# The routed mixture joined batch by batch to the cross attention's program, and the second head's output products spread between the halves of the next queries

**Profiler page.** How to read it: one execution, slowest core, us unless ns; L and a number is a source line. 1 busy time by engine, 2 the same in 40 slices (tenths; PEclk the granted TensorE clock), 3 DMA queues, 4 the chain that set the end, 5 groups by cost and what they waited for, 6 DMA issues and landing times. The chain is left out here.

```text
span 2543.8 us, 38038 instructions
## 1 busy us (share of the span) xinstructions
PE 2398.7 (94%) x11280; PEld 1766.3 (69%) x11280; DVE 1731.7 (68%) x3680; ACT 1188.6 (47%) x2330; POOL 156.3 (6%) x263
## 2 busy tenths in 40 slices
PE   7899998799999899999989999999999999998779
PEld 6555556577777688655557777777777777776457
DVE  6577877778877664667656666666667666666643
ACT  3477756333333432577745444444444444444321
POOL 0000000100000000000030010101010000100100
PEclk9999999899999999999999999999999999999789
DMA  5622201000000135433211000000000000000101
GB/s 167 194 71 72 75 25 43 1 1 0 0 0 1 54 126 165 132 97 92 72 35 66 5 17 4 16 4 16 4 16 11 9 12 8 12 0 0 43 1 66
DMA packets 71914, 110.40 MB, mean 43 GB/s; under 512 B 14266, under 2 KB 25274, under 8 KB 71194
## 3 DMA queue, kind: packets, MB, share of 16 engines
q1 hardware_dynamic: 71834, 109.38, 14.2%
HBM read 75.26 MB, written 34.08 MB: 43 GB/s over the span
## 5 line engine op out<-in xcount | busy, mean ns | idle before, releaser
L3159 DVE SCALAR_TENSOR_TENSOR x_res<-xa_out_bank,xa_den,x_res 128x512 f32 (+1 forms) x256 | 191.4, 748 | 157.9 <-PE xa_out_bank L2706 157.9
L3030 ACT ACTIVATE xa_pT_hi<-xa_t_bank 128x512 fp32r<-128x512 f32 x256 | 149.5, 597 | 125.5 <-PE xa_t_bank L2874 125.5
L501 DVE TENSOR_REDUCE l1s_mx<-l1s_max_bank 128x1 f32<-128x512 f32 x256 | 156.5, 682 | 68.8 <-PE l1s_max_bank L359 68.7
L3041 ACT ACTIVATE xa_prob<-xa_prob,xa_nmax 128x512 f32<-128x512 f32 x256 | 182.7, 716 | 29.7 <-DVE xa_nmax L3126 29.7
L2706 PE MATMUL xa_out_bank<-xa_o_w,xa_o_hi 128*128 128x512 f32 x512 | 173.4, 420 | 22.4 <-DVE x_res L3159 20.7
L3108 DVE TENSOR_TENSOR xa_pT_lo<-xa_t_bank,xa_pT_hi 128x512 fp32r<-128x512 f32 x256 | 175.7, 687 | 22.0 <-ACT xa_pT_hi L3030 17.9
L501 DVE TENSOR_REDUCE l0s_mx<-l0s_max_bank 128x1 f32<-128x512 f32 x256 | 156.7, 682 | 46.3 <-PE l0s_max_bank L359 46.2
L3126 DVE CUSTOM_DVE_ANT_0 xa_prob<-xa_s_bank,xa_mask_bias 128x512 f32<-128x512 f32 x256 | 171.1, 687 | 22.7 <-PE xa_s_bank L2706 11.2
L2166 DVE SCALAR_TENSOR_TENSOR ffn_yT<-ffn_y,ffn_ysc,ffn_yT 128x512 f32<-128x512 f32 x176 | 129.6, 746 | 46.8 <-PE ffn_y L1912 46.7
L2874 PE MATMUL xa_t_bank<-ident,xa_prob 128*128 128x128 f32 x1024 | 150.0, 274 | 0.1
L2874 PEld LDWEIGHTS xa_t_bank<-ident,xa_prob 128*128 128x128 f32 x1024 | 120.2, 140 | 39.7 <-issue 18.3
(11 more groups left out here) (475 smaller groups left out, 5794.5 us busy)
## 6 DMA issues: line engine op xcount, KB each, us to landing
l0s_q<-l_q SPq DMA_DIRECT2D x96, 128.0 KB, 2.4
l1s_q<-l_q SPq DMA_DIRECT2D x96, 128.0 KB, 3.0
l1s_k<-l_k SPq DMA_DIRECT2D x96, 128.0 KB, 3.2
l0s_k<-l_k SPq DMA_DIRECT2D x96, 64.0 KB, 2.4
x_res<-in_x_dram SPq DMA_DIRECT2D x4, 1024.0 KB, 9.9
l_q<-l_q_hi SPq DMA_DIRECT2D x16, 256.0 KB, 2.6
l_q<-l_q_lo SPq DMA_DIRECT2D x16, 256.0 KB, 3.2
l_q<-l_hi SPq DMA_DIRECT2D x16, 256.0 KB, 2.1
```

Of the source, the lines that this page charges most:

```text
L501: dve.tensor_reduce(self.mx[:, j // QT, j % QT:j % QT + 1], self.max_bank[j % 3][:], AX.X, ALU.max)\
L3030: act.activation(pT_hi[:, kt % (QT - 1), :], t_bank[kt % 2][:], ACT.Copy).then_inc(pT_hi_done, 1)
L3041: act.activation(prob[:, q, :], prob[:, q, :], ACT.Exp, bias=nmax[:, q:q + 1], scale=-1.0, accum_out=den[:, r, 0, q:q + 1]).then_inc(exp_d ...
L3159: dve.scalar_tensor_tensor(xt, out_bank[:], den[:, r, 2, q:q + 1], xt, ALU.mult, ALU.add)\
```

**Starting point.**

- time, median of 3: 2545.8 us
- profiled execution, its own time: 2545.78 us
- span of its trace: 2543.8 us
- granted TensorE clock, mean: 0.974
- TensorE products busy: 2398.7 us (94%)
- VectorE busy: 1731.7 us (68%)
- ScalarE busy: 1188.6 us (47%)
- GpSimd busy: 156.3 us (6%)

**Computes.**

```python
def _L1_xattn_ref(text_hidden, vision_tokens, vision_mask, Wq, Wk, Wv, Wo):
    # 16 heads of 128, 8 key-value heads
    ...
    scores = jnp.einsum('bhtd,bhsd->bhts', q, k) / scale
    scores = jnp.where(mask, scores, -jnp.inf)
    attn = jax.nn.softmax(scores, axis=-1)
    out = jnp.einsum('bhts,bhsd->bhtd', attn, v)
    ...
    return out @ Wo

def _L1_ffn_ref(h, Wr, U, V, attr, Wa):
    sc = jnp.einsum('bth,sh->bts', h, Wr)              # 32 experts
    _, idx = jax.lax.top_k(sc, 2)
    m = jax.nn.one_hot(idx, S, dtype=sc.dtype).sum(axis=-2)
    g = jax.nn.softmax(sc, axis=-1) * m
    g = g / (g.sum(axis=-1, keepdims=True) + 1e-08)
    hU = jnp.einsum('bth,shr->btsr', h, U)             # rank 16
    out = jnp.einsum('bts,btsr,srh->bth', g, hU, V)
    aw = jax.nn.sigmoid(attr @ Wa[0])
    gate = (g @ aw)[..., None]
    return out * (0.9 + 0.2 * gate)

x = x + _L1_xattn_ref(_layernorm(x, axis=-1), ctx_1024, mask_BxS2_bf1, ...)
x = x + _L1_ffn_ref(_layernorm(x, axis=-1), ...)
```

**Change tried.** The separate preparation of the mixture (`norm_to_features` with its helpers) and the mixture's own block are removed. A class `Mixture` holds its work as small functions for each engine, and the cross attention's program calls them. Loads, statistics of the tiles, the turning of weights and the first six transposes of x stand in the last two units; scores, choice and gates are computed for one batch at a time; `Mixture.tensor`, `scalar` and `vector` follow the last unit, with the attention's last four output products among them. The mixture's tiles are laid over tiles of the attention, and its banks are the attention's. The last three units are unrolled, where one was before. Independently of that, the output products in the second half of every unit stand ahead of, between and behind two halves of six of the next queries' twelve products, where before they followed each of three groups of four. The diff, cut to its core:

```diff
-def norm_to_features(st, name, loads=(), jobs=(), fills=(), idle=0):
...
-def routed_mixture(st, Wr, U, V, attr, Wa, out):
...
+class Mixture:
...
+    def tensor(self, pe, project_out, added):
+
+        project_out(0)
+        self.turn_x(pe, 6)
+        project_out(1)
+        self.turn_x(pe, 7)
+        self.score(pe, 0)
+        project_out(2)
+        self.turn_scores(pe, 0)
+        self.turn_x(pe, 8)
+        project_out(3)
+        self.turn_x(pe, 9)
+        self.score(pe, 1)
+        self.turn_x(pe, 10)
+        self.turn_x(pe, 11)
+        self.turn_scores(pe, 1)
+        self.hidden(pe, 0, 0)
+        self.score(pe, 2)
+        self.turn_scores(pe, 2)
+        self.turn_gates(pe, 0)
+        self.hidden(pe, 0, 1)
+        self.turn_x(pe, 12)
+        self.turn_x(pe, 13)
+        self.spread_weights(pe, 0, 0)
+        self.turn_x(pe, 14)
+        self.turn_x(pe, 15)
+        self.hidden(pe, 0, 2)
+        pe.wait_ge(added[0], added[1])
+        self.spread_weights(pe, 0, 1)
+        self.score(pe, 3)
+        self.hidden(pe, 0, 3)
+        self.turn_scores(pe, 3)
+        self.spread_weights(pe, 0, 2)
+        self.turn_gates(pe, 1)
+        self.spread_weights(pe, 0, 3)
+        for b in range(1, B):
+            for c in range(self.FC):
+                self.hidden(pe, b, c)
+                self.spread_weights(pe, b, c)
+                self.mix(pe, b - 1, c)
+                if c == 1 and b + 1 < B:
+                    self.turn_gates(pe, b + 1)
+        for q in range(QT):
...
+    def choose(self, dve, b):
+
+        sc, e, g, top, idx, idx_f = self.sc[b % 2], self.e, self.g[b % 2], self.top, self.idx, self.idx_f
+        full = [P, QT, self.NS]
+        numbers = self.number[:].to_broadcast(full)
+        dve.wait_ge(self.sc_taken, b + 1)
+        for q in range(QT):
+            last = dve.max(top[:, q, :], sc[:, q, :])
+        self.link(dve, last)
+        for q in range(QT):
+            last = dve.max_index(idx[:, q, :], top[:, q, :], sc[:, q, :])
+        self.link(dve, last)
+        dve.tensor_tensor(e[:], sc[:], top[:, :, 0:1].to_broadcast(full), ALU.subtract).then_inc(self.e_in, 1)
+        self.link(dve, dve.tensor_copy(idx_f[:], idx[:, :, 0:2]))
+        dve.wait_ge(self.e_in, b + 1)
+        dve.wait_ge(self.made, 1)
+        reached(dve, self.g_turned, b - 1)
+        self.link(dve, dve.tensor_tensor(sc[:], numbers, idx_f[:, :, 0:1].to_broadcast(full), ALU.is_equal))
+        self.link(dve, dve.tensor_tensor(g[:], numbers, idx_f[:, :, 1:2].to_broadcast(full), ALU.is_equal))
+        self.link(dve, dve.tensor_tensor(g[:], g[:], sc[:], ALU.add))
+
+    def gate(self, dve, b):
+
+        e, g, den = self.e, self.g[b % 2], self.den
+        full = [P, QT, self.NS]
+        dve.wait_ge(self.e_out, b + 1)
+        self.link(dve, dve.tensor_reduce(den[:, 0, :], e[:], AX.X, ALU.add))
+        self.link(dve, dve.reciprocal(den[:, 1, :], den[:, 0, :]))
+        self.link(dve, dve.tensor_tensor(e[:], e[:], over(den, 1, full), ALU.mult))
+        self.link(dve, dve.tensor_tensor(g[:], g[:], e[:], ALU.mult))
+        self.link(dve, dve.tensor_reduce(den[:, 0, :], g[:], AX.X, ALU.add))
+        self.link(dve, dve.tensor_scalar(den[:, 0, :], den[:, 0, :], 1e-8, None, ALU.add))
+        self.link(dve, dve.reciprocal(den[:, 1, :], den[:, 0, :]))
+        self.link(dve, dve.tensor_tensor(g[:], g[:], over(den, 1, full), ALU.mult))
+        self.link(dve, dve.tensor_tensor(e[:], g[:], self.aw[:, 2:3, :].to_broadcast(full), ALU.mult))
+        self.link(dve, dve.tensor_reduce(den[:, 2, :], e[:], AX.X, ALU.add))
+        self.link(dve, dve.tensor_scalar(den[:, 3, :], den[:, 2, :], 0.2, 0.9, ALU.mult, ALU.add))
+        dve.tensor_tensor(g[:], g[:], over(den, 3, full), ALU.mult).then_inc(self.g_ready, 1)
...
+    def vector(self, dve, add_attended):
+
+        self.scales(dve, 1)
+        add_attended(0)
+        self.norm.tile_stats(dve, 12)
+        self.take_x_lo(dve, 6)
+        add_attended(1)
+        self.norm.tile_stats(dve, 13)
+        self.take_x_lo(dve, 7)
+        add_attended(2)
+        self.norm.tile_stats(dve, 14)
+        self.take_scores(dve, 0)
+        self.take_x_lo(dve, 8)
+        add_attended(3)
+        self.norm.tile_stats(dve, 15)
+        self.take_x_lo(dve, 9)
+        self.norm.combine(dve, 2, batch_tiles(3))
+        self.choose(dve, 0)
+        self.take_x_lo(dve, 10)
+        self.take_x_lo(dve, 11)
+        self.take_scores(dve, 1)
+        self.finish_attributes(dve)
+        self.scales(dve, 2)
+        self.gate(dve, 0)
+        self.choose(dve, 1)
+        self.take_scores(dve, 2)
+        self.take_gates_lo(dve, 0)
+        self.take_x_lo(dve, 12)
+        self.take_x_lo(dve, 13)
+        self.weigh_hidden(dve, 0)
+        self.take_x_lo(dve, 14)
+        self.take_x_lo(dve, 15)
+        self.take_z_lo(dve, 0)
+        self.weigh_hidden(dve, 1)
+        self.take_z_lo(dve, 1)
+        self.gate(dve, 1)
+        self.take_scores(dve, 3)
+        self.weigh_hidden(dve, 2)
+        self.take_z_lo(dve, 2)
+        self.choose(dve, 2)
+        self.take_gates_lo(dve, 1)
+        self.weigh_hidden(dve, 3)
+        self.take_z_lo(dve, 3)
+        self.gate(dve, 2)
+        for b in range(1, B):
+            for c in range(self.FC):
+                i = b * self.FC + c
+                self.weigh_hidden(dve, i)
+                self.take_z_lo(dve, i)
+                self.add(dve, b - 1, c)
+                if b == 1 and c == 0:
+                    self.choose(dve, 3)
+                if b == 1 and c == 2:
+                    self.gate(dve, 3)
+                if c == 1 and b + 1 < B:
+                    self.take_gates_lo(dve, b + 1)
+        for q in range(QT):
+            self.add(dve, B - 1, q)
 
...
-def cross_attention(st, ctx_in, mask, Wq, Wk, Wv, Wo):
+def cross_attention(st, *args):
+    st.xa_args = args
+
+
+def routed_mixture(st, *args):
+    st.stage(attend_and_mix, *st.xa_args, *args)
+
+
+def attend_and_mix(st, ctx_in, mask, Wq, Wk, Wv, Wo, *mixture_args):
 
 
...
             unit(0, 0)
-            with eng.Fori(0, NU // 2 - 1) as j:
+            with eng.Fori(0, NU // 2 - 2) as j:
                 unit(2 * j + 1, 1)
                 unit(2 * j + 2, 0)
-            unit(NU - 1, 1)
+            for u in range(NU - 3, NU):
+                unit(u, u % 2)
 
         def is_last(u):
             return isinstance(u, int) and u == NU - 1
+
+        def before_last(u):
+            return isinstance(u, int) and u == NU - 2
 
         def is_first(u):
...
@@ -2836,26 +2907,23 @@
                         last = pe.transpose(bank_b[:, q * HX:(q + 1) * HX], vT[:, q * P:(q + 1) * P], st.ident[:])
                     last.then_inc(v_done, 1)
 
-                def project_q(u, r, part):
+                def project_q(u, r, m0, m1):
 
                     cols = bass.ds(u % B * S, S)
                     pairs = [(w[:, c, r * HX:(r + 1) * HX], x[:, c, cols]) for c in range(KC)
                              for w, x in ((q_w[0], st.xT_hi), (q_w[0], st.xT_lo), (q_w[1], st.xT_hi))]
-                    if part:
-                        for m in range(KC * part, KC * part + KC):
-                            last = pe.matmul(bank_a[:], *pairs[m], start=False, stop=(m == 3 * KC - 1))
-                        if part == 2:
-                            last.then_inc(q_done, 1)
-                        return
-                    pe.wait_ge(split, u // B * (2 * PIECES) + 6)
-                    pe.wait_ge(ring.lo_done, QT * (u + 1) if isinstance(u, int) and u < B else T)
-                    if r == 0:
-                        pe.wait_ge(k_lo_done, u + 1)
-                        reached(pe, q_lo_done, 2 * u)
-                    else:
-                        pe.wait_ge(k_lo_done, NU if is_last(u) else u + 2)
-                    for m in range(KC):
-                        pe.matmul(bank_a[:], *pairs[m], start=(m == 0), stop=False)
+                    if m0 == 0:
+                        pe.wait_ge(split, u // B * (2 * PIECES) + 6)
+                        pe.wait_ge(ring.lo_done, QT * (u + 1) if isinstance(u, int) and u < B else T)
+                        if r == 0:
+                            pe.wait_ge(k_lo_done, u + 1)
+                            reached(pe, q_lo_done, 2 * u)
+                        else:
+                            pe.wait_ge(k_lo_done, NU if is_last(u) else u + 2)
+                    for m in range(m0, m1):
+                        last = pe.matmul(bank_a[:], *pairs[m], start=(m == 0), stop=(m == 3 * KC - 1))
+                    if m1 == 3 * KC:
+                        last.then_inc(q_done, 1)
 
                 def score(u, s, r, q):
...
@@ -2911,11 +2979,11 @@
                             else:
                                 project_out(n - 1, 1 - r, q)
 
-                        def next_q(part):
+                        def next_q(m0, m1):
                             if r == 0:
-                                project_q(u, 1, part)
```

(165 more changed lines are left out.)

656 lines of the change are left out of this document (321 added, 335 removed).

**Outcome.** Run time went down by 1.3%.

The changed kernel took 2511.42 us (median of 4, 2505.45 to 2514.85) against 2544.71 us of the kernel before measured beside it. The ratio is 0.9867, 95% interval 0.9855 to 0.9879: faster by 33 us. The time lies in the range given (2474 to 2514), but the forecast was 2491.

The account below looks back on a forecast made before the run. VectorE was taken to bound the mixture until its last stretch, then TensorE's products. Last unit's end near 2354 (2 more before it), 50 to 2405, products 78, tail 6: span near 2489; forecast 2491 us, 2474 to 2514.

Parts of the forecast that it names:

- the spread: Output products in each unit's second half: worth nothing; one wait of about 0.4 us goes, another for the low half comes.
- full clock in the batches: Mixture's batches after 2405 us: TensorE's 360 products at 10 us for 46, 78 us.
- half clock throughout the batches: Mixture's batches: products run throughout at clock 0.50, 78 us more, about 2569 us; chance of slower 0.02.
- the last unit's term: Attention's last unit: about 16 us of VectorE work, part fitting its gaps, end near 2354; 2 more in the unit before.
- the stretch to the first output product: Behind the last unit: some 43 us of VectorE work, estimated at 50 with waits, to 2405.
- the batches and the tail: Mixture's end: 360 products take 78 us, then the tail after TensorE's last product stays 6 us.

**Why the prediction was right in direction and its time 20 us too short.**

**The cause of the gain.** The time fell by 33 us (ratio 0.9867) because the mixture's first choice of experts comes 38 us earlier: 61.0 us after the attention's last unit opens, where it was 98.9. (A unit is told here from one low half of o to another: VectorE's subtraction that ends each half of a unit.) From the choice to the mixture's first output product both kernels take 40 us, and all that comes later got 4.8 us longer. The choice no longer waits for a barrier with the loads behind it, nor for the preparation and the scores of all four batches.

Two parts of this were tried by runs. With the last unit's share of the preparation put back behind that unit the kernel still had a ratio of 0.9884, so the overlap is worth some 4 us at most. With the attention's last four output products also put back ahead of the preparation it had 0.9908, so laying them beside other work is worth some 6 us. Both steps are at the edge of the noise (0.002). The other 23 us or so stay with neither. For these the two traces give the place, not a run: from the attention's last sum to the first choice the kernel before took 61.3 us, the one with both put back 31.5. Of these 29.8 us,

- 13.5 lie between the last sum and the first turned weight (13.6 us before, 0.06 after), where the barrier, the loads and, beside them, VectorE's sixteen statistics were;
- 6.9 between that weight and batch 0's scores (33.5 against 26.7), where eight tiles are prepared first instead of sixteen;
- 9.4 between these scores and the choice (14.2 against 4.8), where the kernel before scored the other three batches.

Some 9 us of it are lost again in that run: its last sum comes 4.0 us later, with the eight moved statistics ahead of it, and from its first output product to the end it takes 4.8 us longer, so that its trace is 21.3 us shorter. No run put the barrier or the choice for all batches back by itself. The 6.9 us have a rival that no run touched either: the normalising of the tiles went from VectorE (8.5 us, busy 9.3 of 10 us there) to ScalarE (12.3 us), and 2.5 us of low halves from VectorE to GpSimd.

**Right: the spread is worth nothing.** The prediction held that the wait for the sum is only exchanged for one on the low half of o. Over 850 us of attention units TensorE waited 13.9 us for the sum before; after, 6.4 for the sum and 7.0 for the low half. With the output products put back to their old places and the mixture joined it waited 13.5 us for the sum, and the ratio was 0.9869, the same as with the spread.

**Right: full clock in the batches.** The one way to a slower kernel that the prediction named, half clock throughout the batches, did not come: they ran at 1.00 from 2430 us on.

**Wrong: the last unit's term, 9 us.** The prediction gave the unit about 16 us of VectorE's work and let about half of it fit into gaps, to end near 2354 us. (It counted twelve statistics there, and eight transposed tiles in the last two units; eight of the statistics stand in the unit before, and the tiles are six.) The unit ended at 2362.99: it went from 26.9 to 42.8 us, by 15.9, for 13.6 us more of VectorE's work. VectorE had 9.8 us of idle time in the unit before the change and 12.0 after it, so the gaps took up nothing. VectorE did its operations in the order of its program, and what mattered was what stood behind the new work. Between the two halves 4.7 us of low halves of u and attributes stood ahead of two maxima; ScalarE waited 4.35 us for those, TensorE 4.52 for the sum behind them. With the maxima put first and the attributes moved into an earlier wait, the second half went from 23.7 to 19.2 us and the kernel to a ratio of 0.9846, 5 us faster; from the unit's opening to the end the trace has 184.0 us instead of 190.9. The first half grew too, from 14.5 to 19.1 us; there the combining of the statistics (1.3 us) stands ahead of the maxima in the same way, TensorE waits 2.29 us for the sum behind them, and no run moved it. That filling the unit bought next to nothing is shown by the run with the preparation behind the unit: its first choice came 62.7 us after the unit's opening, against 61.0.

**Wrong: the stretch to the first output product, 7 us.** It was put at 50 us, of which 43 VectorE's work, and took 57.6 from the end of the last low half. VectorE's work in it was 36.9 us, so the work was put too high and the waits, 7 us, much too low: they were 20.7. That the two misses partly cancel is luck. The engines wait for each other there in their orders: batch 0's gates were ready at 2389.73 us, but TensorE's turning of them also waits for a copy of batch 2's scores that stands behind the whole choice of batch 1 on VectorE, until 2392.64. After that wait of 2.77 us TensorE ran at the 0.50 level up to 2397 us. The copy's place was not tried by a run. With TensorE's waits filled by products that nobody reads, and the clock at 1.00, the same stretch, from the start of the last low half, took 53.5 us instead of 58.3.

**Wrong by a little: the batches and the tail, 6 us.** From the first output product to TensorE's last one it was 82.4 us, not 78: the first twelve products ran at the lower clock (4.58 us; twelve took 2.88 in the kernel before), and the turning of later batches' gates is in it, which the sum left out. The tail was 7.4 us, not 6; in the kernel before it was 6.7.

**The clock, a cause or a consequence.** With 75 products that nobody reads put into TensorE's waits, the clock stood at 1.00 from 2310 to 2490 us and the kernel had a ratio of 0.9848, so the clock costs some 5 us where it falls, at the edge of the noise; the trace agrees, with 181.5 us from the last unit's opening to the end instead of 190.9. But the last unit still took 39.9 us, so it isn't why the unit is long. With the maxima first and these products together the ratio was 0.9839 (0.9822 to 0.9855), which doesn't settle how much of the two 5 us is one loss. The traces place them apart: the order shortens the unit (37.1 us alone, 37.6 with both), the filled waits the stretch behind it (53.5 us alone and with both, 57.2 with the order alone). The Trainium skill, TensorE: Matmul & The Clock Gate, Part 1, says that the clock has two levels, is throttled by default and is released by activity. The traces agree: after the wait of 4.52 us a product took 0.63 us instead of 0.40, and with the waits filled no stretch of 10 us from 2310 to 2490 us was below 1.00.

**What to carry to other kernels.**

Before work is put into an engine's gaps, look at what stands next in that engine's program and who waits for it: here 13.6 us of such work lengthened the unit by 15.9, and putting two maxima ahead of 4.7 us of it gave 4.5 back. When two stages are joined, ask what the new stage's first decision waits for. Here that was a barrier, loads issued behind it, and the preparation and scores of batches that the decision did not need, and taking these away is where the traces put most of the gain; putting the preparation into the old stage's last unit brought some 4 us at most. A wait that is named in the table of waits isn't yet a gain: moving the product that waits for the sum only made it wait for the operand before it (13.9 us before, 6.4 and 7.0 after).

**What the runs showed of the hardware.**

Each switch of ScalarE between Sqrt and Exp shows as a table load of 1.28 us in the timelines of the changed kernel. The Trainium skill, ScalarE: Activation LUTs, section What ACT_TABLE_LOAD costs, gives 1283 ns for the load and about 1380 ns more for a drain. The trace agrees with the load and shows no drain beside it: in the last unit of the changed kernel the next operation started 0.02 us behind the load (2336.14 + 1.28 to 2337.44), and the one before had ended 0.01 us ahead of it.

The changed kernel's own runs lie further apart than those of the kernel before (9.4 us against 4.9), and they go with the granted clock: 2505.45 us at 0.983, 2510.07 at 0.980, 2512.77 and 2514.85 at 0.979. With 75 products that nobody reads put into TensorE's waits the runs lay within 2.6 us (2501.79 to 2504.43).
